# VectorE's row minimum placed one chunk later in the first 120 attention rows

### What does this kernel compute?

```python
q, k, v = x @ Wq.T, x @ Wk.T, x @ Wv.T          # 16 query heads, 4 KV heads, 128 wide; rope on q, k
scores = einsum('bhqd,bhkd->bhqk', q, k) * DH ** -0.5
scores = where(iq >= ik - 128, scores, -inf)    # causal, with 128 keys ahead
attn = softmax(scores); out = (attn @ v) @ Wo.T
x = layernorm(x + out)
# fp4 weights with a scale per group of 128
y = (silu(x @ Wg.T) * (x @ Wu.T)) @ Wd.T
y = y / sqrt(mean(y * y) + 1e-6)
x = layernorm(x + y)                            # x: 4 x 4096 x 2048
```

### Which lines change?

The minimum of row s-1 is taken inside row s, after its first chunk, for rows up to 119; row 120's first chunk is the last that a minimum follows. From row 120 on, it stands at its row's end as before.

```diff
+LAG_MIN = 120
...
+            def row_min(s):
+                v.wait_ge(vS, CH0[s + 1])
+                v.tensor_reduce(mneg[:, s % 4:s % 4 + 1], mm[:, s % 4, :U_CH[s // 4]], AX.X,
+                                ALU.min).then_inc(vM, 1)
...
                         v.tensor_scalar(S_row(s)[:, 1024 * e:1024 * e + wid],
                                         sbuf2(n)[:, :wid], -SCALE, None, ALU.mult, ALU.min,
                                         accum_out=mm[:, s % 4, e:e + 1]).then_inc(vS, 1)
+                        if e == 0 and 1 <= s <= LAG_MIN:
+                            row_min(s - 1)
...
-                if s < NROW:
-                    v.wait_ge(vS, CH0[s + 1])
-                    v.tensor_reduce(mneg[:, s % 4:s % 4 + 1], mm[:, s % 4, :U_CH[u]], AX.X,
-                                    ALU.min).then_inc(vM, 1)
+                if LAG_MIN <= s < NROW:
+                    row_min(s)
```

### What did one profiled run look like?

The page is one execution under the profiler, slowest core; times in us unless marked ns, Lnnn a source line. Parts: engine busy times, 40 slices in busy tenths (PEclk is TensorE's granted clock), DMA queues, the critical chain, the costliest instruction groups (busy, mean ns, idle before and its releaser), DMA issues.

```text
span 3425.7 us, 57193 instructions; the slowest of 8 cores (3415.8 to 3425.7 us)
## 1 busy us (share of the span) xinstructions
PE 3291.7 (96%) x20768; PEld 1823.4 (53%) x20768; DVE 2303.1 (67%) x4580; ACT 1089.1 (32%) x1365; POOL 88.0 (3%) x106
## 2 busy tenths in 40 slices
PE   6999989999988999999999999999999999999997
PEld 2776756666666766544444444444444444444443
DVE  2665679998888776466666665555576666655557
ACT  0000029999998766411111110000011211100103
POOL 0000000000001000100000000000000000000000
PEclk9999999999999999999999999999999999999998
DMA  9724225665557533483333221322222222211114
GB/s 167 129 53 77 55 64 103 121 126 104 112 112 124 117 84 98 128 199 115 93 96 111 83 81 41 87 62 62 72 101 86 102 75 89 75 50 40 62 38 175
DMA packets 421971, 322.57 MB, mean 94 GB/s; under 512 B 344640, under 2 KB 355008, under 8 KB 411840
## 3 DMA queue, kind: packets, MB, share of 16 engines
q1 hardware_dynamic: 413824, 281.17, 31.2%
q0 software_dynamic: 7872, 37.75, 6.9%
HBM read 212.96 MB, written 71.30 MB: 83 GB/s over the span
## 4 chain that ended last, share of the span: by engine, by line
PE 89%; DVE 4%; issue 4%; DMA 2%; ACT 2%; POOL 0%; DVEq 0%; ACTq 0%; SPq 0%; POOLq 0%
PE ps L633 35%; PE ps L648 16%; PE ps L425 7%; PE ps L457 6%; PE ps L555 4%; PE ps L485 3%; PE ps L585 3%; PE ps L414 3%; PE ps L514 3%; PE ps L420 3%; DVE Sbig L880 3%; PE ps L659 1%; PE ps L543 1%; PE ps L560 1%; DMA wk<-wk_in 1%
## 5 line engine op out<-in xcount | busy, mean ns | idle before, releaser
L633 PE MATMUL ps<-x2T,dec 128*128 128x512 bf16 x5504 | 1190.0, 379 | 2.8 <-DVE yst L1080 2.8
L633 PEld LDWEIGHTS ps<-x2T,dec 128*128 128x128 bf16 x5504 | 538.9, 98 | 653.7 <-issue 5.5
L648 PE MATMUL ps<-dec,hT 128*128 128x512 bf16 x2592 | 563.0, 379 | 8.6 <-DVE hT L1063 3.2
L880 DVE TENSOR_SCALAR_CACHE_REDUCE Sbig<-ps 128x1024 f32<-128x1024 f32 (+3 forms) x456 | 492.0, 1121 | 40.6 <-PE ps L457 21.5
L648 PEld LDWEIGHTS ps<-dec,hT 128*128 128x128 bf16 x2592 | 252.8, 98 | 318.8 <-issue 18.3
L457 PE MATMUL ps<-K,Qt 128*128 128x512 bf16 (+2 forms) x1264 | 374.0, 364 | 44.2 <-DVE Sbig L880 32.0
L943 DVE TENSOR_SCALAR dec<-X 128x512 uint16<-128x512 uint16 x792 | 183.1, 287 | 312.7 <-PE ps L648 201.9
L787 ACT ACTIVATE sil<-ps 128x512 f32<-128x512 f32 x176 | 95.6, 595 | 840.4 <-PE ps L633 835.6
L955 DVE TENSOR_TENSOR dec<-dec,X 128x2048 bf16<-128x2048 f16 x264 | 323.6, 1226 | 28.9 <-DVE dec L953 1.8
L695 ACT ACTIVATE Pbig<-Sbig,mneg 128x4096 bf16<-128x4096 f32 (+13 forms) x94 | 298.4, 3174 | 15.0 <-DMA Td1h<-Pbig 8.6
L555 PE MATMUL ps<-V,PTs 128*128 128x128 bf16 (+1 forms) x3120 | 288.9, 219 | 14.0 <-ACT Oraw L713 10.9
(11 more groups left out here) (113 smaller groups left out, 2933.7 us busy)
## 6 DMA issues: line engine op xcount, KB each, us to landing
X<-units_in SPq DMA_DIRECT2D x264, 256.0 KB, 2.6
xs<-x_in POOLq DMA_DIRECT2D x7, 2048.0 KB, 19.3
wq<-wq_in POOLq DMA_DIRECT2D x4, 2048.0 KB, 82.7
qd<-Qst SPq DMA_DIRECT2D x64, 128.0 KB, 1.9
Qt<-qd SPq DMA_DIRECT2D x16, 512.0 KB, 5.0
ond<-Ost SPq DMA_DIRECT2D x16, 512.0 KB, 3.3
wo<-wo_in POOLq DMA_DIRECT2D x16, 512.0 KB, 30.9
xw<-xres_in SPq DMA_DIRECT2D x32, 256.0 KB, 3.6
```

Of the source, the lines that this page charges most:

```text
L633: ins = te.matmul(bank(4 * (m % 2) + 2 * up + half), wt[:, n, 128 * b:128 * b + 128], x2T[:, 4 * n + b, 512 * half:512 * half + 512], star ...
L648: ins = te.matmul(bank(tt), hT[:, 11 * n + b, 128 * tt:128 * tt + 128], wt[:, n, :], start=(b == 0 and n == 0), stop=(b == 10 and n == 3))
L880: v.tensor_scalar(S_row(s)[:, 1024 * e:1024 * e + wid], sbuf2(n)[:, :wid], -SCALE, None, ALU.mult, ALU.min, accum_out=mm[:, s % 4, e:e + 1 ...
```

### How long did it take before?

| | us |
|---|---|
| median of 3 runs | 3421.59 (3419.77 to 3900.52) |
| the profiled execution | 3427.24 |
| its span, slowest core | 3425.7 |
| PE busy | 3291.7 (96%) |
| DVE busy | 2303.1 (67%) |
| ACT busy | 1089.1 (32%) |

### What happened to the run time?

New time over old: 1.0198, so slower.

The changed kernel took 3490.47 us (median of 5 runs) against 3422.67 us: the ratio is 1.0198, 95% interval 1.0178 to 1.0218. It is slower by 68 us, and whether by more than 2% the interval leaves open. In some executions one die ran at a lower granted clock: the medians count them, the ratios, the traces and the times of single runs leave them out, and without them the two medians are 3489.30 and 3422.13 us, 67 us apart.

A forecast was written before the change was run, and what follows sets the result against it. ScalarE was taken as the bound where the change acts; 117 rows x 0.62 us = 73 us, plus 1 us for the first rows, on 3422.67 us gave 3496 us, range 3468 to 3515.

The forecast's parts named there:

- The main cause: With two score buffers, exponential, next row's first chunk and late minimum become one ring, 5.1 us per row.
- ScalarE sets the pace: In slices 7 to 12 ScalarE is 90% busy or more, with only 0.48 us free between two rows.
- The ring's part outside the exponential: Sum readout to VectorE 0.19 us, chunk 1.22, minimum 0.16 (partly overlapped), to the exponential's start 0.20; together 1.70 to 1.80.
- The pace: Per row, 5.1 us in the ring against 4.49 us before; 117 rows x 0.62 us = 73 us.
- The transpose evictions fall into the gap: ScalarE's transpose evictions (1.06 us for two), and mostly the output eviction, no longer count; they took less than the gap.
- TensorE and VectorE fit inside the ring: VectorE, under 5 us a row, and TensorE need no more than the ring's time per row.
- VectorE's saving: The minimum's 0.1 us wait after the last chunk's sum is covered: at best 120 x 0.1 = 12 us.
- The way to the other side: Evictions already fill ScalarE for the chunk's time, the ring does not close, only VectorE's 12 us are seen: 3410 us.
- No later stage wins the time back: Later stages cannot recover the loss, since TensorE is 90% busy or more there.

### Why was the prediction right?

The forecast was 3496 us (3468 to 3515), slower; it measured 3490.47 us against 3422.67 us. It gave most weight to slower by over 2%; the ratio of 1.0198 (1.0178 to 1.0218) leaves that open. The mechanism held. That the time came within 6 us is in part luck, as errors in several terms offset each other.

**The main cause** is as forecast. VectorE writes a row's scores in chunks into one of two buffers, and the first chunk of a row must wait until the exponential of two rows back has read its buffer. The late minimum stands behind that chunk, and the next exponential waits for the minimum. So exponential, first chunk, minimum and next exponential form a ring. It set the gap (from the end of an exponential's sum readout to the start of the next exponential) at 1.58 to 1.70 us, where it had averaged 1.15 us. Over rows 4 to 120 that is 57 of the 64 us by which these rows grew on core 4, from 525.1 us to 588.7 us; five longer gaps brought the rest. With the minimum put ahead of the chunk, behind the same waits, the kernel took 3425.27 us (before: 3422.18 us on that chip). Behind two chunks it took 3619.26 us. With a third score buffer in rows 86 to 127, rows 88 to 120 fell from 141.3 us to 126.2 us although the minimum stayed late.

**ScalarE sets the pace before the change.** Right: within these rows it idled 0.26 us a row before, and 0.75 us after. Its busy time hardly moved (1089 to 1094 us), and the growth of the gaps between its exponentials (116 x 0.55 us = 64 us) is the time lost in these rows.

**The ring's part outside the exponential, 1.70 to 1.80 us.** Right in mechanism, some 0.1 us too long: it measured 1.64 us in the regular rows. I had taken the full 1.22 us of the chunk. In the changed trace the minimum starts 1.15 us into the chunk, beside its readout. And I had taken 0.36 us from the minimum's start to the exponential's, read off one row that is the first of a group of four; over the four rows of a group it measured 0.36, 0.30, 0.30 and 0.25 us, so 0.30 us on average. Against the 1.75 us in the middle of the range, that is 0.11 us x 116 rows = 13 us too much.

**The pace, 5.11 us a row after against 4.49 us before.** Rows 4 to 120 measured 588.7 us and 525.1 us, 5.08 us and 4.53 us a row. The pace after came out nearly right by luck, since a few irregular rows filled half of what the shorter ring left: on core 4 five gaps of over 2 us hold 6.5 us more than regular ones. The pace before was read too fast by 0.04 us a row. The 22.2 us that I gave to rows 0 to 3 end at the start of row 3, so 4.49 us is the mean of rows 3 to 123, with four short rows of 3.6 us at the end that the change doesn't touch. The sum was 73 us for these rows; 64 us was measured.

**The transpose evictions fall into the gap, and mostly the output eviction too.** Right: two evictions (1.06 us) lie within the 1.59 us from 704.54 us to 706.13 us on core 0, and 0.62 us of it is idle. In a row with an output eviction as well, 0.20 us stayed idle. These evictions are also why one chunk in the ring cost only 0.55 us a row, and a second one, behind which nothing was left to do, 1.13 us.

**TensorE and VectorE fit inside the ring.** In most rows, not in all. On core 0 six exponentials waited for a minimum whose chunks had waited for TensorE while its granted clock was 0.50 (the 1.2 GHz level), and the gaps before them were 3.2 to 3.6 us. They hold 10 us that the forecast had no term for.

**VectorE's saving, 12 us at best.** It isn't seen: the minimum's own wait is covered, but VectorE then waits for the buffer, 99 times instead of 8, 95.7 us instead of 12.3 us.

**The way to the other side, a ring that does not close since evictions fill ScalarE.** Not so: on average they fill 0.94 us of the gap. For the ring without the chunk it does hold, as the 3425.27 us show.

**No later stage wins the time back.** Right within a few us: row 128 started 62 to 68 us later on four cores, and the whole span of these cores grew by 58 to 68 us. Three of them kept the loss within 1 us, one won 5 us back.

### What carries over to other kernels?

Before an instruction is put behind other work on its engine, list what that work waits for. If one of its waits is for the consumer of the instruction's own result, even a row back, a pipeline turns into a ring, and its length is the sum of the links: here 3.38 + 1.64 us. Compare that sum with the present period of the bounding engine; work that this engine does inside the ring's gap is free up to the gap's length, and only the excess counts. With the instruction behind the wait but ahead of the long work, the loss was all but gone (3425 us here); a spare buffer took most of it away in the rows that had one. With the minimum late, neither made the kernel faster than it was before.

### What did the runs show of the hardware?

The looser pace brought some longer gaps through TensorE's clock. TensorE in the changed kernel, core 0:

```profile
594.71 0.59 PE L459 MATMUL ps<-K,Qt 128*128 128x512 bf16 x2
597.19 0.27 PE L557 MATMUL ps<-V,PTs 128*128 128x128 bf16 x2 [1.88 <-ACT Oraw L715]
...
598.24 1.06 PE L459 MATMUL ps<-K,Qt 128*128 128x512 bf16 x2
```

TensorE waited 1.88 us for ScalarE's output eviction. The first matmuls behind the wait still ran as fast as before; then the same pair of matmuls took 1.06 us instead of 0.59 us. The busy times by stretch (of PE, PEld, DVE, ACT and POOL, then the granted clock, the DMA share and GB/s) show it too. The clock has two levels, 1.2 and 2.4 GHz; 0.50 is the lower one, and figures between are means over both. Changed kernel, core 0:

```profile
598.00:600.00 2.00, 2.00 (x12) 1.45 (x10) 0.59 (x3) 2.00 (x1) 0.08 (x1) 0.50 1.16 218
570.00:710.00 140.00, 119.34 (x1140) 87.27 (x1138) 110.49 (x214) 116.81 (x101) 6.24 (x6) 0.93 0.51 97
```

And before, same core:

```profile
570.00:710.00 140.00, 129.32 (x1342) 96.85 (x1364) 134.02 (x255) 137.10 (x117) 7.28 (x7) 1.00 0.62 116
```

VectorE then waited for the scores, and the exponential behind it came 3.3 us after the last one's readout, not 1.6 us:

```profile
599.43 1.23 DVE L887 TENSOR_SCALAR_CACHE_REDUCE Sbig<-ps 128x1024 f32<-128x1024 f32 x1 [1.41 <-PE ps L459]
...
604.39 3.71 ACT L697 ACTIVATE Pbig<-Sbig,mneg 128x4096 bf16<-128x4096 f32 x1 [2.30 <-DVE mneg L872]
```

The Trainium skill (TensorE: Matmul & The Clock Gate, section HAM oscillation — how this bites in real kernels) describes a clock that falls in waits between bursts of matmuls, so that the next burst runs slow. The drop here, from 0.59 to 1.06 us a pair, agrees as to a slow burst behind a wait, though it came 0.7 us after the wait had ended.

On core 0 six gaps of over 2 us hold 10 us more than regular ones, on core 4 five hold 6.5 us. Each of the six on core 0 has the same history: TensorE waited 1.88 to 1.97 us for the output eviction, then its granted clock was 0.50 for 2 us or more, and VectorE waited 1.4 to 2.0 us for the scores of a chunk. So the slow clock accounts for up to 10 of the 68 us on that core. It comes with the minimum behind a chunk: from 570 to 710 us the granted clock was 1.00 on cores 0 and 4 with the minimum at the row's end (with two buffers and with three) or ahead of the chunk, and 0.93 to 0.98 with it behind one chunk (with two buffers and with three) and 0.94 behind two (core 4). No run held the clock up under the late minimum.

Before, core 4 had five gaps of over 2 us as well (8.0 us more than the mean), but four of them ended with a wait for the transposing DMA: ScalarE waited for it 7 times and 8.6 us in all. With the longer period that wait fell to 0.6 us. So the ring also hid an older wait.

The time from the minimum's start to the exponential's, where ScalarE stands idle for it, depends on the row's place in its group of four, and not on the kernel: 0.36 us for the first row, 0.30 us for the second and third, 0.25 us for the fourth after the change; before, 0.36 us for the first and 0.25 us for the fourth too. Two of these on core 4 of the changed kernel, the first row of a group and the fourth:

```profile
706.94 0.15 DVE L872 TENSOR_REDUCE mneg<-mm 128x1 f32<-128x4 f32 x1
...
707.30 4.06 ACT L697 ACTIVATE Pd<-Sbig,mneg 128x4096 bf16<-128x4096 f32 x1 [0.73 <-DVE rr L868]
```

```profile
701.66 0.15 DVE L872 TENSOR_REDUCE mneg<-mm 128x1 f32<-128x4 f32 x1
...
701.90 3.60 ACT L697 ACTIVATE Pbig<-Sbig,mneg 128x3968 bf16<-128x3968 f32 x1 [0.62 <-DVE mneg L872]
```

The profile names the reciprocal `rr`, which starts 0.07 us after the minimum, as the first one's releaser; in the kernel's text that exponential waits for a reciprocal four rows older, so what ended its wait is the minimum. In the kernel's text the exponential of the first row has three waits ahead of it, those of the second and third two, and that of the fourth one. About 0.05 us for each further wait, even one long met, would fit all four; no run changed the waits alone. With the 0.19 us ahead of the chunk and its 1.15 us, these links add up to the regular gaps: 1.70, 1.64, 1.64 and 1.59 us.
